# The first loads of a scan made steps of the stage before it, a tile scaled one unit later, two table loads moved

## The chip, the cores and the metric

The kernel runs on the 8 cores of one Trainium2 chip. Each core computes one of the 8 images, and the cores exchange nothing. The time is that of the slowest core, in microseconds (us), for one execution; before the change it was 2327.02 us (median of 3 runs, 2326.05 to 2336.22). The engines are PE (TensorE: matrix products; PEld its weight loads), DVE (VectorE), ACT (ScalarE), POOL (GpSimd) and SP (SyncE), which here only issues DMAs, all on one queue. Each engine has its own instruction stream, worked off in order; they meet at semaphores.

## The reference

An image of 64 x 64 positions and 192 channels goes through two layers. The first is a state-space block with a depthwise convolution, two scans, a gate and an MLP. The second splits the channels: the left half goes through three convolutions, the right half through a layer norm, a projection to 2 x 192 channels, a depthwise 3 x 3 convolution with SiLU, and a selective scan in four directions k over 4096 positions:

```
xr_n = _ln(xr, ln_g, ln_b)
xz = jnp.einsum('bhwc,ec->bhwe', xr_n, in_proj_w)
xi, z = (xz[..., :D_INNER], xz[..., D_INNER:])
xi = jax.nn.silu(_conv(xi, conv2d_w, conv2d_b, groups=D_INNER))
...
x_dbl = jnp.einsum('bkdl,kcd->bkcl', xs4, x_proj_w)
delta = jax.nn.softplus(jnp.einsum('bkrl,kdr->bkdl', dts, dt_proj_w) + dt_proj_b[None, :, :, None])
...
    h = jnp.exp(d_t[..., None] * A) * h + (d_t * u_t)[..., None] * b_t[:, :, None, :]
    return (h, jnp.einsum('bkdn,bkn->bkd', h, c_t))
...
ys = jnp.moveaxis(ys, 0, -1) + Ds[None, :, :, None] * xs4
```

The four directions are added, normalised, gated with silu(z) and projected; the input is added at the end. There are 192 channels with 16 states each, so 4 x 3072 recurrences of 4096 steps.

## The kernel before

**Stages.** A function `order` lists all steps (name, index, part) of the whole program, and each engine walks through that list and emits what it has to do for a step. So the list is the order of every engine's stream. Stage a and b are the first layer's projections and scans; c its gate and MLP; e the norm, projection and convolution of layer two's right half, in 8 strips of 512 positions (e.ln, e.inproj, e.conv); f prepares the scan's inputs; s is the scan; d, g and h (left half, sums, output) are woven into it.

**The middle stage's end.** Strip 7 of e is normalised (ACT: Ln and Exp for 1/sigma, DVE: product), projected on PE (4 products: two rows for the convolution, two for the gate z), and convolved. A late strip's half (96 channels) has 5 taps on PE (f32 products of 512 columns, each in two passes) and 4 multiply-adds on DVE, which then adds PE's part and raises the semaphore `half`; it counts to 16 in this stage, 2 a strip. Then ACT takes the SiLU of two strips at once and SP stores them to the DRAM tensor `xcd`.

**Stage f** has 16 indices p of two units each; p covers direction pair, 1024 positions and 96 channels. f.project computes the 38 rows of B, C and the step's factors (stored to `bcd`). f.steps: 4 products on PE, for each two passes of ACT from PSUM (Relu and Abs). f.soft: ACT's Exp and Ln over 1024 columns and an addition on POOL, that is the softplus, stored by SP to `dld`. f.drive: POOL multiplies it with the convolved row. f.rest splits the product into three bf16 parts (PE and ACT) and SP stores them to `ptd`. Before, the list has p = 0 wholly and the steps and softplus of p = 1 woven into the end of e; what is left of p = 1 and p = 2 to 15 is spread over slots of the scan (`streams`: list, first slot, last slot).

**The scan** has 384 units (direction k, 1024 positions c, 32 channels d, 8 channels by 16 states in two halves g), 96 a direction. A slot u works on unit u. SP loads its decay steps to a ring of 3 tiles `DE` (two units each, broadcast over 8 rows), the bf16 parts to `PT` (four units), the rows of B and C to `BRS` (24 units, 4 broadcast transfers of 128 x 1024 floats), and a "partner" tile `PA` for four units, which holds xs4 (for k = 0, 1) or the sum of another direction. PE expands the drive (`s_expand`), ACT makes the decay (`s_decay`: Exp with scale A, tile `SC`), DVE multiplies the drive with B and runs the recurrence (`TENSOR_TENSOR_SCAN`), POOL multiplies with C, PE sums over states into `PY`, to which it first adds the partner tile; ACT evacuates (`YS`). For the first 96 units ACT scales `PA` by D before PE uses it, in slot 4v + 1 for group v; PE uses it in slot 4v + 3. Rings bind them: the scan of unit w waits for POOL's product of unit w - 4, POOL's product of w for PE's sum of w - 3.

**The hand-over.** The scan's tiles lie where stage e had its image `YE`, weights and gate tiles. At slot 0 SP runs `X.take_over(sp, "e")`, which waits until all of stage e has been computed and stored, and then issues in one go: B and C rows (`fetch_bc`, 4 DMAs), two groups of bf16 parts (`fetch_pt`, 3 DMAs each), three decay-step tiles (`fetch_de`) and the first partner tile. Later ones are issued in slots: decay steps in each even slot, parts in each fourth, B and C rows of the next 24 units in slot 24n + 3 with the next partner tile right behind.

**Tables.** ACT needs a table loaded for its functions (ACT_TABLE_LOAD). In the set-up of the first layer's scan (`b_setup`) it loads that of exp and ln by hand in parts 1 and 3.

## Time and profile before

The profiled execution took 2336.22 us, the highest of the three; the span of its slowest core, core 7, is 2334.3 us.

| what | value |
|---|---|
| execution that was profiled | 2336.22 us |
| span of core 7 (others 2285.8 to 2321.7) | 2334.3 us |
| busy: PE, DVE, ACT, POOL | 1812.1, 1708.7, 1233.7, 1455.9 us |
| DMA, share of 16 engines; mean rate | 52.5%; 136 GB/s |
| mean granted clock of PE on core 7 | 0.872 |
| ACT's wait for partner tiles (13 times in all) | 70.0 us |
| ACT's longest wait for decay steps | 22.4 us |

A busy share is a mean over stages with different limits, so the stretches are read one by one. In a timeline a row that ends in brackets says how long the engine had been idle and which instruction released it. Start times count from the span's start.

### The profile page before, as it was taken

The page shows a single profiled execution, that of the slowest core. Times are in us where ns is not written, and L with a number is a line of the kernel's source. Part 1 is how long each engine was busy: PE and PEld are TensorE (multiplying, and loading weights), DVE is VectorE, ACT ScalarE, POOL GpSimd, SP SyncE. Part 2 cuts the span into 40 slices and gives each one's busy share as a digit, 9 for nine tenths or more (in the row PEclk, how much of TensorE's full clock was granted, in tenths as well). Part 3 has the DMA queues.
Part 4 walks back from the last instruction along what each step waited for, and adds up shares of the span by engine and source line. Part 5 has one row for each costly group of instructions (what it writes and reads, how often), then busy time and mean ns, then how long its engine had stood idle before and what let it go on. Part 6 is the DMA issues. An engine that isn't in the chain of part 4 may idle for free. (4 is left out here: it accounts for less than half of the span.)

```text
span 2334.3 us, 29858 instructions; the slowest of 8 cores (2285.8 to 2334.3 us)
## 1 busy us (share of the span) xinstructions
PE 1812.1 (78%) x9778; PEld 818.4 (35%) x9778; DVE 1708.7 (73%) x1460; ACT 1233.7 (53%) x2228; POOL 1455.9 (62%) x782
## 2 busy tenths in 40 slices
PE   6995999799998956777666666647887787685877
PEld 3554888644443322222211111112222222241525
DVE  3683666442244556988979999899999998998694
ACT  3554555323455647866756656545555544454452
POOL 1224777520110226977968888688988888887683
PEclk9997999999999978888877877767989998887678
DMA  3433444543221266666665665676565567669363
GB/s 97 130 129 103 126 126 127 156 143 107 68 75 52 67 137 155 175 163 166 170 149 144 166 162 147 174 168 144 139 159 151 136 160 175 156 156 195 82 156 86
DMA packets 172736, 319.79 MB, mean 137 GB/s; under 512 B 32124, under 2 KB 89704, under 8 KB 172584
## 3 DMA queue, kind: packets, MB, share of 16 engines
q1 hardware_dynamic: 172584, 317.88, 52.5%
q8 instruction: 81, 1.33, 0.3%
q14 instruction: 71, 0.58, 0.1%
HBM read 226.31 MB, written 91.49 MB: 136 GB/s over the span
## 5 line engine op out<-in xcount | busy, mean ns | idle before, releaser
L1919 POOL TENSOR_TENSOR SC<-SC,BRS 128x1024 f32<-128x1024 f32 x384 | 901.1, 2359 | 235.1 <-PE PY L714 131.0
L1761 DVE TENSOR_TENSOR_SCAN SC<-SC,CR,PU 128x1024 f32<-128x1024 f32 x245 | 575.0, 2347 | 79.0 <-ACT SC L1117 48.1
L714 PE MATMUL PU<-PTS,SELB 128*128 128x512 bf16 x658 | 234.8, 444 | 345.8 <-DVE SC L1761 321.6
L1117 ACT ACTIVATE SC<-SC,A 128x1024 f32<-128x1024 f32 x329 | 375.3, 1142 | 152.4 <-DMA SC<-dld 152.2
L1541 DVE TENSOR_TENSOR PU<-PU,BRS 128x1024 f32<-128x1024 f32 x329 | 398.0, 1210 | 52.9 <-PE PU L714 52.6
L714 PE MATMUL PY<-SC,CB 128*32 128x256 f32 x3072 | 281.6, 448 | 0.8 <-ACT YS L1117 0.8
L714 PEld LDWEIGHTS PU<-PTS,SELB 128*128 128x128 bf16 x658 | 53.0, 103 | 542.2 <-issue 534.5
L714 PE MATMUL PU<-RA,RB 128*128 128x64 f32 (+3 forms) x768 | 208.9, 418 | 15.9 <-DVE RA L1541 13.2
L1761 DVE TENSOR_TENSOR_SCAN SC<-SC,PU 128x1024 f32<-128x1024 f32 x84 | 192.1, 2287 | 36.9 <-ACT SC L1117 27.2
L714 PE MATMUL PB<-RA,PX 96*128 96x512 f32 x288 | 166.6, 668 | 0.6 <-ACT SC L1117 0.6
L1850 POOL TENSOR_TENSOR RB<-RA,RB 128x768 f32<-128x768 f32 x64 | 116.0, 1813 | 79.5 <-issue 67.3
L1117 ACT ACTIVATE RA<-PB 96x512 bf16<-96x512 f32 (+4 forms) x241 | 110.0, 465 | 89.7 <-PE PB L714 61.7
L714 PEld LDWEIGHTS PY<-SC,CB 128*32 128x32 f32 x3072 | 70.4, 117 | 219.9 <-issue 179.5
L714 PEld LDWEIGHTS PU<-RA,RB 128*128 128x128 f32 (+2 forms) x768 | 112.2, 189 | 96.0 <-issue 80.3
L1925 POOL TENSOR_TENSOR SC<-SC,BRS 128x1024 f32<-128x1024 f32 x55 | 129.6, 2356 | 16.4 <-ACT SC L1117 16.1
L1117 ACT ACTIVATE SC<-PB 128x512 f32<-128x512 f32 x110 | 61.2, 595 | 122.1 <-PE PB L714 87.8
L1544 DVE SCALAR_TENSOR_TENSOR T<-RA,V,T 128x512 f32<-128x512 f32 x96 | 82.1, 855 | 53.5 <-POOL T L1811 51.0
L1872 POOL TENSOR_TENSOR RA<-RA 128x1536 f32<-128x1536 f32 x8 | 27.4, 3428 | 145.4 <-DMA RA<-y0d 145.3
L714 PE MATMUL PB<-RA,RB 128*128 128x64 f32 (+2 forms) x484 | 111.9, 379 | 2.4 <-issue 2.4
L1117 ACT ACTIVATE RA<-PU 128x384 f32<-128x384 f32 (+2 forms) x194 | 74.6, 385 | 63.8 <-DVE PU L1541 43.5
L714 PE MATMUL PY<-PA,CB 128*128 128x256 f32 x144 | 61.9, 522 | 58.3 <-ACT YS L1117 50.7
L1811 POOL TENSOR_TENSOR T<-T,PX 128x512 f32<-128x512 f32 x24 | 33.6, 1402 | 117.5 <-ACT PX L1117 117.5
(298 smaller groups left out, 3105.0 us busy)
## 6 DMA issues: line engine op xcount, KB each, us to landing
SC<-dld SPq DMA_DIRECT2D x192, 512.0 KB, 5.7
BRS<-bcd SPq DMA_DIRECT2D x64, 512.0 KB, 9.4
PTS<-ptd SPq DMA_DIRECT2D x288, 64.0 KB, 4.3
ptd<-RA SPq DMA_DIRECT2D x22, 576.0 KB, 4.4
RA<-y0d SPq DMA_DIRECT2D x16, 768.0 KB, 6.2
yd<-YS SPq DMA_DIRECT2D x96, 128.0 KB, 4.0
tkd<-RB SPq DMA_DIRECT2D x32, 262.0 KB, 2.7
RA<-tkd SPq DMA_DIRECT2D x32, 262.0 KB, 3.4
```

The costliest lines, as they stand in the source:

```text
L714: return nc.tensor.matmul(out, w, x, start=start, stop=stop, skip_group_check=True)
L1117: return ac.activation(out, in_, f, **kw)
L1541: return v.tensor_tensor(out, a, b, op)
L1544: return v.scalar_tensor_tensor(out, a, s, b, op0, op1)
L1761: v.tensor_tensor_scan(h, a, x, 0.0 if first else K.CR[:, gi:gi + 1], MUL, ADD).then_inc(S["s_scan"], 1)
L1811: po.tensor_tensor(o, o, o8, ADD).then_inc(S["side"], 1)
L1850: po.tensor_tensor(K.MM[u % 2].rearrange("p (h t) -> p h t", h=6), K.EE[u % 2].rearrange("p (h t) -> p h t", h=6), K.GS[u % 2].unsqueeze(1 ...
L1872: po.tensor_tensor(K.Y0, K.Y0, K.Y1, ADD).then_inc(S["c_ysum"], 1)
L1919: po.tensor_tensor(K.HC[:, w % NHC, :], K.H[:, w % NH, :], K.BR[:, (w // 24) % NBR, 1, w % 2, :], MUL).then_inc(S["s_mulC"], 1)
L1925: po.tensor_tensor(K.H[:, w % NH, :], K.H[:, w % NH, :], K.BR[:, (w // 24) % NBR, 0, w % 2, :], MUL).then_inc(S["po_mul"], 1)
```

## The change

The three loads of slot 0 become a step `s.first` with three parts, which the list places behind e.conv(4, 8), e.conv(5, 8) and e.conv(6, 0). B and C rows are loaded in part 0, to a half of `BRS` that stage e no longer uses (`br(4 * 1024)` skips it); the first decay-step tile in part 1, behind `half` 12; part 2 holds the bf16 parts, two more decay-step tiles and the first partner tile in the order in which the scan uses them, behind the second gate tile's store. The full take-over of SP moves to slot 3, ahead of the next B and C rows. ACT waits for `half` 16 ahead of the first decay, DVE for the last in-projection ahead of the first scan. A partner tile of direction 0 or 1 waits for the stores of its own strips only.

Of stage f only p = 0's first unit stays in the stage (`opening`); the rest of p = 0 and p = 1 (`second`) goes to slots 0 to 5.5 of the scan, and the following stream starts in slot 2 in place of 0. The partner tile is scaled in slot 4v + 2 in place of 4v + 1. In `b_setup` the first table load moves ahead of the take-over wait, and the second goes away.

```diff
+        "s.first": [TURN] * 3,
...
-    chain = [[step for name in ("f.project", "f.steps", "f.soft", "f.drive", "f.rest") for step in drive
-              if step[:2] == (name, i)] for i in range(2)]
+    opening = [("f.project", 0, 0), ("f.project", 0, 1), ("f.steps", 0, 0), ("f.steps", 0, 1), ("f.soft", 0, 0),
+               ("f.soft", 0, 2)] + [("f.drive", 0, 0), ("f.rest", 0, 0), ("f.rest", 0, 1), ("f.rest", 0, 2)]
+    second = [step for step in drive if step[1] == 0 and step not in opening]
+    second = [step for name in ("f.steps", "f.soft", "f.drive") for step in second if step[0] == name] + \
+        [("f.steps", 1, q) for q in range(4)] + [("f.soft", 1, q) for q in range(4)] + \
+        [step for step in second if step[0] == "f.rest"] + \
+        [step for name in ("f.drive", "f.rest") for step in drive if step[:2] == (name, 1)]
...
-    streams = [(chain[1], 0, 4), (drive[:soon], 0, 16), (drive[soon:half], 16, 68), (drive[half:], 68, 160),
+    streams = [(second, 0, 5.5), (drive[:soon], 2, 16), (drive[soon:half], 16, 68), (drive[half:], 68, 160),
...
-    first += merged(mlp[mlp_end:], chain[0])
+    late = mlp[mlp_end:]
+    some = late.index(("e.conv", 6, 0))
+    late = merged(late[:some], opening) + late[some:]
+    for n, used in enumerate((("e.conv", 4, 8), ("e.conv", 5, 8), ("e.conv", 6, 0))):
+        late.insert(late.index(used) + 1, ("s.first", 0, n))
+    first += late
...
+        br(4 * 1024)
...
         if p == 1:
+            ac.preload_act_table_set("natural_log_exp_and_others")
             X.take_over(ac, "a")
-            ac.preload_act_table_set("natural_log_exp_and_others")
...
         if p == 3:
-            ac.preload_act_table_set("natural_log_exp_and_others")
...
             if u == 0:
+                ac.wait_ge(*X.at("half", 16, "e"))
                 s_decay(0)
...
-            if u % 4 == 1 and u // 4 < 24:
+            if u % 4 == 2 and u // 4 < 24:
...
+            if w == 0:
+                v.wait_ge(*X.at("e_p", 32))
...
-            sp.wait_ge(*X.at("xco", 32 * e_silus(7)))
+            sp.wait_ge(*X.at("xco", 32 * e_silus(2 * c + 1)))
...
+    def s_first(_, p):
+        if p == 0:
+            fetch_bc(0)
+        if p == 1:
+            sp.wait_ge(*X.at("half", 12, "e"))
+            fetch_de(0)
+        if p == 2:
+            sp.wait_ge(*X.at("zo1", 64))
+            fetch_pt(0)
+            fetch_de(1)
+            fetch_pt(1)
+            fetch_de(2)
+            fetch_partner(0)
...
-        if u == 0 and p == 0:
-            X.take_over(sp, "e")
-            fetch_bc(0)
-            for n in range(NPT):
-                fetch_pt(n)
-            for n in range(ND):
-                fetch_de(n)
-            fetch_partner(0)
...
+            if u == LAG:
+                X.take_over(sp, "e")
```

SP's queue at the hand-over, before and then after the change. `dld` holds decay steps, `zd` the gate, `xcd` convolved strips, `ptd` bf16 parts; `SC<-dld` is a decay-step tile of the scan and `BRS<-bcd` its B and C rows.

```order
L1962 DMA dld<-T0 96x1024
L1962 DMA dld<-T1 96x1024
L1962 DMA zd<-PTS 96x2x512
L1962 DMA xcd<-RB 96x1024 x2
L1962 DMA dld<-B2 96x1024
L1962 DMA dld<-X2 96x1024
L1962 DMA ptd<-RA 96x3x1024 x2
L1962 DMA xcd<-RB 96x1024 x2
L1962 DMA BRS<-bcd 128x1x1024 x4
L1962 DMA PTS<-ptd 32x1024 x6
L1962 DMA SC<-dld 128x1x1024 x3
L1962 DMA PA<-xcd 128x1x256
```

The same place of SP's stream after the change:

```order
L1973 DMA dld<-T0 96x1024
L1973 DMA BRS<-bcd 128x1x1024 x4
L1973 DMA zd<-PTS 96x2x512
L1973 DMA ptd<-RA 96x3x1024
L1973 DMA xcd<-RB 96x1024 x2
L1973 DMA SC<-dld 128x1x1024
L1973 DMA PTS<-ptd 32x1024 x3
L1973 DMA SC<-dld 128x1x1024
L1973 DMA PTS<-ptd 32x1024 x3
L1973 DMA SC<-dld 128x1x1024
L1973 DMA PA<-xcd 128x1x256
L1973 DMA xcd<-RB 96x1024 x2
```

The scan's loads stood behind the last store `xcd<-RB`; now B and C rows stand behind the first decay store, and all the others ahead of that last store. Three stores `dld` of p = 0 and 1 and one `ptd` are no longer ahead of them.

ACT at the hand-over, before and after, from the last SiLU (`RB<-RB`) on. `SC<-SC,A1` is a decay of the scan; rows with `V` are f.steps, `PX<-PX` an Exp and with `ONE` a Ln of f.soft.

```order
L1117 ACT_TABLE_LOAD
L1117 ACTIVATE RB<-RB 96x2x1024
L1340 ACT_TABLE_LOAD
L1117 ACTIVATE SC<-SC,A1 128x1024
L1117 ACTIVATE T0<-PB2 128x512
L1117 ACTIVATE SC<-SC,A1 128x1024
L1117 ACTIVATE T1<-PB0 128x512
L1117 ACTIVATE XT<-PB1,V 96x512 x2
L1117 ACTIVATE PX<-RA 96x1024
L1117 ACTIVATE PX<-PB2 96x512
L1117 ACTIVATE XT<-PB0,V 96x512 x2
L1117 ACTIVATE SC<-SC,A1 128x1024
```

The same place of ACT's stream after the change:

```order
L1126 ACT_TABLE_LOAD
L1126 ACTIVATE RB<-RB 96x2x1024
L1348 ACT_TABLE_LOAD
L1126 ACTIVATE SC<-SC,A1 128x1024
L1126 ACTIVATE T1<-PB0,V 96x512
L1126 ACTIVATE PX<-PB0,V 96x512
L1126 ACTIVATE T1<-PB1,V 96x512
L1126 ACTIVATE PX<-PB1,V 96x512
L1126 ACTIVATE SC<-SC,A1 128x1024
L1126 ACTIVATE PX<-PX 96x1024
L1126 ACTIVATE PX<-PX,ONE 96x1024
L1126 ACTIVATE B2<-PB2,V 96x512
```

Between the first decays there are now the step and softplus passes of p = 0's second unit and of p = 1, which before stood ahead of the SiLU.

ACT at group 1 of the scan, before and after. `PA<-PA` is the scaling of the partner tile; the decay behind it is that of unit 7 before, and of unit 8 after.

```order
L1117 ACTIVATE SC<-SC,A1 128x1024
L1117 ACTIVATE CR<-SC 128x1
L1117 ACTIVATE B2<-PB0,V 96x512
L1117 ACTIVATE RA<-PB0,V 96x512
L1117 ACTIVATE PA<-PA,DV0 128x256
L1117 ACTIVATE XI<-XI 96x1024
L1117 ACTIVATE SC<-SC,A1 128x1024
L1117 ACTIVATE CR<-SC 128x1
```

The same place of ACT's stream after the change:

```order
L1126 ACTIVATE SC<-SC,A1 128x1024
L1126 ACTIVATE CR<-SC 128x1
L1126 ACTIVATE PX<-PX,ONE 96x1024
L1126 ACTIVATE YS<-PY 128x256
L1126 ACTIVATE PA<-PA,DV0 128x256
L1126 ACTIVATE B2<-PB2,V 96x512
L1126 ACTIVATE RA<-PB2,V 96x512
L1126 ACTIVATE SC<-SC,A1 128x1024
L1126 ACTIVATE CR<-SC 128x1
```

The scaling stood ahead of the decay of unit 7; now it stands behind it, and behind the evacuation `YS` of the group before.

## Rows read from the trace of the kernel before

**Rows 1.** Busy time by stretch; then granted clock, DMA share, GB/s

```profile
800.00:840.00 40.00, 37.63 (x91) 14.11 (x89) 38.81 (x36) 26.50 (x35) 21.09 (x8) 1.00 0.28 84
840.00:868.00 28.00, 4.81 (x10) 2.21 (x11) 1.24 (x2) 5.59 (x5) 0.00 (x0) 0.57 0.92 186
868.00:912.00 44.00, 27.82 (x95) 9.95 (x93) 24.13 (x14) 29.93 (x48) 25.60 (x11) 0.83 0.65 150
912.00:948.00 36.00, 27.60 (x131) 10.02 (x132) 30.98 (x19) 35.27 (x60) 30.74 (x14) 0.92 0.51 149
```

**Rows 2.** Timeline of DVE: start, length, what, [idle before, releaser]

```profile
805.78 8.24 DVE L1544 SCALAR_TENSOR_TENSOR RB<-SC,V,RB 96x512 f32<-96x512 f32 x3
...
815.23 2.31 DVE L1544 SCALAR_TENSOR_TENSOR RB<-SC,V,RB 96x512 f32<-96x512 f32 x3
...
839.11 0.68 DVE L1541 TENSOR_TENSOR RB<-RB,PU 96x512 f32<-96x512 f32 x1
...
868.00 2.29 DVE L1761 TENSOR_TENSOR_SCAN SC<-SC,PU 128x1024 f32<-128x1024 f32 x1 [2.53 <-ACT SC L1117]
```

**Rows 3.** Timeline of ACT, last strips to first decay

```profile
799.02 0.63 ACT L1117 ACTIVATE SC<-SC 96x512 f32<-96x512 f32 x1
...
822.48 1.04 ACT L1117 ACTIVATE RA<-RA 96x1024 f32<-96x1024 f32 x1
823.43 1.13 ACT L1117 ACTIVATE XI<-XI,ONE 96x1024 f32<-96x1024 f32 x1
824.47 1.13 ACT L1117 ACTIVATE RA<-RA,ONE 96x1024 f32<-96x1024 f32 x1
...
841.22 1.91 ACT L1117 ACTIVATE RB<-RB 96x2048 f32<-96x2048 f32 x1
...
866.82 1.15 ACT L1117 ACTIVATE SC<-SC,A 128x1024 f32<-128x1024 f32 x1 [22.38 <-DMA SC<-dld]
```

**Rows 4.** Timeline of the DMA queue of SP, the scan's first loads

```profile
844.24 4.55 SPq L1962 DMA_DIRECT2D BRS<-bcd  x4
...
857.32 2.65 SPq L1962 DMA_DIRECT2D SC<-dld  x3
```

**Rows 5.** Timeline of DVE: scans of units 7, 16, 31, 55, 59, 79

```profile
912.82 2.29 DVE L1761 TENSOR_TENSOR_SCAN SC<-SC,PU 128x1024 f32<-128x1024 f32 x1 [12.52 <-ACT SC L1117]
...
947.83 2.29 DVE L1761 TENSOR_TENSOR_SCAN SC<-SC,PU 128x1024 f32<-128x1024 f32 x1 [0.96 <-ACT SC L1117]
...
1011.06 2.35 DVE L1761 TENSOR_TENSOR_SCAN SC<-SC,CR,PU 128x1024 f32<-128x1024 f32 x1 [6.42 <-ACT SC L1117]
...
1105.83 2.35 DVE L1761 TENSOR_TENSOR_SCAN SC<-SC,CR,PU 128x1024 f32<-128x1024 f32 x1 [4.45 <-ACT SC L1117]
...
1124.06 2.35 DVE L1761 TENSOR_TENSOR_SCAN SC<-SC,CR,PU 128x1024 f32<-128x1024 f32 x1 [3.03 <-ACT SC L1117]
...
1210.26 2.35 DVE L1761 TENSOR_TENSOR_SCAN SC<-SC,CR,PU 128x1024 f32<-128x1024 f32 x1 [13.66 <-ACT SC L1117]
```

**Rows 6.** Timeline of ACT, the partner tile scaled at unit 31

```profile
1008.53 0.51 ACT L1117 ACTIVATE PA<-PA,DV 128x256 f32<-128x256 f32 x1 [7.30 <-DMA PA<-xcd]
```

**Rows 7.** Timeline of PE in the last strips

```profile
814.88 8.80 PE L714 MATMUL PU<-SC,BRS 96*96 96x512 f32 x20 [0.23 <-DVE RB L1541]
```

**Rows 8.** Groups of ACT, 868 to 948 us: busy us, mean ns

```profile
L1117 ACT ACTIVATE T<-PB,V 96x512 f32<-96x512 f32 x8 | 5.5, 684 | 0.6 <-PE PB L714 0.6
```

**Rows 9.** Timeline of all engines where the first scan is set up

```profile
191.43 1.28 ACT L1176 ACT_TABLE_LOAD   x1 [6.38 <-DVE RB L1541]
...
195.79 2.93 PE L714 MATMUL PU<-RA,RB 128*128 128x384 f32 x4 [13.23 <-DVE RA L1541]
```

**Rows 10.** DMA issues, 990 to 1003 us: count, KB, us to landing

```profile
SC<-dld SPq DMA_DIRECT2D x2, 512.0 KB, 15.7
```

**Rows 11.** Timeline of the DMA queue of SP, decay steps behind the partner tile

```profile
994.55 1.21 SPq L1962 DMA_DIRECT2D SC<-dld  x1
```

More of the change, by code:

```diff
@@ L227, in order @@
     soon, half = drive.index(("f.rest", 2, 5)) + 1, drive.index(("f.rest", 7, 5)) + 1
-    follow = [[(name, 1, q) for q in range(4)] for name in ("f.steps", "f.soft")]
-    chain[0][12:12], chain[0][10:10] = follow[1], follow[0]
-    chain[1] = [step for step in chain[1] if step not in follow[0] + follow[1]]
-    streams = [(chain[1], 0, 4), (drive[:soon], 0, 16), (drive[soon:half], 16, 68), (drive[half:], 68, 160),
+    streams = [(second, 0, 5.5), (drive[:soon], 2, 16), (drive[soon:half], 16, 68), (drive[half:], 68, 160),
                (listed(Order.left_half), 176, 310)]
@@ L2309, in sync_steps @@
           "d.begin": d_begin, "d.load": d_load, "d.conv3": d_conv3, "e.begin": e_begin, "e.conv": e_conv, "e.image": e_image,
-          "e.inproj": e_inproj, "f.project": f_project, "f.soft": f_soft, "f.rest": f_rest, "s": s_slot,
+          "e.inproj": e_inproj, "f.project": f_project, "f.soft": f_soft, "f.rest": f_rest, "s.first": s_first, "s": s_slot,
           "g.load": g_load, "h.load": h_load, "h.rest": h_rest, "h.final": h_final}
```

## The prediction, made before the changed kernel was run

> **What bounds the kernel now.** I read the spans of the cores first: they spread over 48 us but all pass through the same stages, so the argument is made on the slowest. Then the busy time by stretch [rows 1]. The reader is to see one hole: from 840 to 868 us TensorE works 4.81 us of 28, VectorE 1.24, GpSimd nothing, while the DMA engines are 92% busy at 186 GB/s. This is where the middle stage hands over to the scan. Ahead of it TensorE is full (37.63 of 40); behind it ScalarE works 29.93 of 44 and 35.27 of 36 us.
>
> The timelines of the engines say what the hole waits for. VectorE ends the last convolution at 839.11 + 0.68 = 839.8 and starts the first scan at 868.00 [rows 2], 28.2 us later. ScalarE ends its last SiLU at 843.13 and idles 22.38 us for the decay tile [rows 3]. SyncE issues the scan's first loads only behind the stage's last store: B and C rows at 844.24, decay steps not before 857.32 [rows 4]. So 3.3 us are ScalarE's tail, 23.7 us transfers that nothing needs to start so late, and 1.2 us the first decay.
>
> Third, the starts of the scans on VectorE. Of 96 units in direction 0 most follow each other at 3.5 to 3.6 us; the long gaps come before units 7, 31, 55, 59 and 79, with VectorE waiting 12.52, 6.42, 4.45, 3.03 and 13.66 us for a decay from ScalarE [rows 5]. ScalarE is stuck there in front of the scaling of the partner tile, whose transfer stands behind four of B and C rows, 2.1 MB (7.30 us at unit 31 [rows 6]).
>
> **The change part by part.** The sum is made on the profiled execution: 2336.22 us, span 2334.3, the highest of three runs whose median is 2327.02. What is taken off there is taken off the median.
>
> *When the convolutions end.* From the last strip's normalisation (ScalarE's Exp ends at 799.65 [rows 3]) to 839.8 are 40.1 us, and TensorE is its limit. A product of 512 columns takes 8.80 / 10 = 0.88 us (two passes each [rows 7]). Four step products (3.5 us) and one of the two output units (two such products and four in bf16 of one pass, which I put at half a pass or 0.22 us: 2.6 us) leave this stretch: 6.1 us. Ahead of it four evacuations by ScalarE leave the way to the Exp: 4 x 0.58 = 2.3 us (0.684 less an overlap of 0.10 [rows 8]), and about 1 us that they waited for TensorE. Against that TensorE now stands some 1.7 us in front of the first output unit, since GpSimd's product for it comes only after two passes behind the Exp. About 2.5 us more come from VectorE, which before ended last and not TensorE: three multiply-adds took 8.24 us beside a burst of four GpSimd passes and 2.31 us without [rows 2], there are two bursts, and two of the eight passes stay. Sum 6.1 + 3.3 - 1.7 + 2.5 = 10.2: the convolutions end near 829.6. Bounds: 4 us (if TensorE only trades waits) to 14 us (VectorE alone: seven pieces of 3.5 us from 796, with 4 us for the two GpSimd passes, would end at 825).
>
> The Trainium skill (SBUF — State Buffer, Who interferes with whom) calls the port pair of VectorE and GpSimd an exclusive lock, so the loser blocks for a whole instruction. The two rows above agree. By the same rule, if the scans fell under it, the six GpSimd passes that move into the scan would hold VectorE up (rival f). The rows speak against that: a scan takes 2.29 us at 868.00 with GpSimd idle [rows 2] and 2.29 at 947.83 [rows 5], where GpSimd is busy 30.74 of 36 us [rows 1].
>
> *From there to the first scan.* The loads are now steps of the stage: B and C rows go out behind the first decay store (near 801), decay steps, partials and partner tile behind the store of strips 4 and 5 (near 815). ScalarE still has SiLU 1.91, table load 1.28 and decay 1.15 [rows 3, 9]: the first scan at 829.6 + 4.4 = 834.0, 34 us earlier. What covers the loads is the convolution of strips 5 to 7. The cover is thin: B and C 2.1 MB, decay steps 1.6, partials and partner 0.5, and the stores between them 2.1 make 6.3 MB, at 186 GB/s 34 us, so all of it lands only near 835; but the first decay needs only some 5 MB of it (828). If the cover fails, 1 to 5 us come back.
>
> Waits that are added: SyncE waits for half 12 and for the second gate store, behind it stand the partials, the partner tile and the store of strips 6 and 7, which nobody needs soon; ScalarE for half 16, with nothing but decays behind it; VectorE for in-projections that are long done; SyncE's take-over at slot 3, whose conditions are met by then. I take them at 0, at most 1 us.
>
> *What comes back.* The work taken out of the stage now runs in slots 0 to 5 on ScalarE: 12 evacuations x 0.58 = 7.0, three Exp at 0.95 and three Ln at 1.04 (distance of successive starts [rows 3]) = 6.0, one copy of 0.95 with four of half the width = 2.9; together 15.9 us. Before, ScalarE worked 29.93 + 35.27 = 65.2 us in the 80 us from 868 to 948, unit 16 starting at 947.83 [rows 1, 5]; of its 14.8 idle us 12.5 were the partner tile's. Now it has 81.1 us of work and is the bound itself. With 3 us of small waits unit 16 starts at 834 + 84 = 918: 30 us earlier. The stall at unit 7 is gone in this: ScalarE comes to that tile only after 45 us of own work, near 878, and its transfer, issued near 865 and about 15 us on its way (as the loads in [rows 10]), costs at most 2 us there, part of the 3. Bounds: no wait at all gives 33 us; if ScalarE were busy only 80% of the time, 81.1 / 0.8 = 101 us and 13 us earlier. Before, beside the tile's wait, it was busy 96% there, so I stay near 30.
>
> GpSimd gets six passes of 2.4 us more in these slots, 56.3 + 14 = 71 us of 84 [rows 1]: not the bound. TensorE has room.
>
> *Partner tile one unit later.* ScalarE issues one more decay before it waits, so each stall shrinks by up to one unit, 3.6 us, unless the next pair's decay steps, in the same queue, are as late. At unit 31 they go out at 994.55 and take 15.7 us [rows 10, 11], so they land at 1010.3, 1.8 us after the tile's 1008.53; that leaves 3.2. Behind unit 16: 31 gives 3.2, 55 and 79 3.6 each, 59 2.9, four small ones 1.7: 15 us. Bounds 4 (the decay loads as late as the tile) and 19. TensorE needs the scaled tile one slot later still, after GpSimd's product, so the shift costs it nothing, at most 0.4 us a group.
>
> *Tables.* The load at 191.43 stands between the wait for VectorE and the first pass [rows 9]; ahead of the wait it is hidden in 6.38 us of idleness: 1.3 us. The second load removed there lies beside TensorE's product, which waited for VectorE: 0, at most 1.3. The Trainium skill (ScalarE: Activation LUTs, What ACT_TABLE_LOAD costs) gives 1283 ns for a load and 1380 ns more for a drain at each switch. The row has the first, and the next activation starts 10 ns behind it; with the drain the gain would be 2.7 and the total 1.4 larger.
>
> *Sum.* 30 + 15 + 1.3 = 46 us: 2336.2 becomes 2290, the median 2281. The scan goes at its own pace behind unit 96, so the shift should reach the end whole.
>
> **The rivals.**
> (a) The scan's start does not hold its lead: interleaved waits of ScalarE, TensorE and GpSimd in slots 0 to 16 pull ScalarE to 80%. For it: the order of the three engines is fixed and GpSimd's lag is long. Against it: 35.27 of 36 us [rows 1]. 13 + 15 + 1.3 = 29: 2298.
> (b) The wait moves from the tile to the next decay steps: 30 + 4 + 1.3 = 35, 2292; with a late hand-over (4 us instead of 10.2) 2298. For it: both stand in one queue behind the same 2 MB. Against: 55 and 79, where decays ran without a DMA wait right behind the tile.
> (c) Better: the convolutions end at VectorE's 825 and ScalarE is packed: 37 + 18 + 1.3 = 56, 2271 or below.
> (d) No change: the loads, though issued earlier, share the stage's DMA queue so that its stores come late by as much; then only small gains, 2320. Against: 0.28 of the DMA is used from 800 to 840 [rows 1].
> (e) Slower: the scaled tile now comes right ahead of TensorE's use. If TensorE stood for it in each of the 24 groups and the wait went through GpSimd to VectorE, each would cost up to one scaling and one unit, 4 us, 96 in all less the 31 gained: 2392. It decides from 1.3 us a group (31 / 24). Against: in the rows TensorE's sum waits for GpSimd's product, 2.4 us behind the scan, and the scaling is done by then.
> (f) GpSimd's six moved passes hold up the scans on VectorE, as its bursts held up the convolutions: 6 x 2.4 = 14 us back, 32, 2295. Against: the two scans of 2.29 us, beside a resting and a busy GpSimd.
>
> **How the numbers follow.** Forecast (2271 to 2290) 0.52, (a) 0.17, (b) 0.12, (c) 0.09, (d) 0.04, (e) 0.04, (f) 0.02. Low end 2264, inside (c); high end 2302, past (a), (b) and (f). About 0.5% (12 us) is what a measurement of this kernel tells from no change: faster 0.92, same 0.04, slower 0.04.
>
> **What would show it.** First scan near 834 (830 to 839), convolution end near 830; ScalarE over 90% busy in the first 80 us of the scan; unit 16 near 918; no DMA wait of ScalarE at the first decay; gaps before units 8, 32, 56, 80 in place of 7, 31, 55, 79, each 3 to 4 us shorter. Wrong if unit 16 starts after 930, if the gaps keep their size, or if from unit 96 on the lead shrinks by over 5 us.

## The result

The changed kernel takes 2298.69 us (median), the kernel before, run beside it, 2331.62. The ratio is 0.9859 with a 95% interval of 0.9819 to 0.9900, that is 33 us less (23 to 42 of 2327). 46 were forecast. The median lies in the range of 2264 to 2302, but above the forecast's own band (2271 to 2290), at the 2298 with which rivals (a) and (b) were priced.

| what (profiled executions) | before | after |
|---|---|---|
| execution; span of core 7, the slowest in both | 2336.22; 2334.3 us | 2286.15; 2284.0 us |
| spans of the cores; their mean | 2285.8 to 2334.3; 2308.4 us | 2255.3 to 2284.0; 2271.2 us |
| busy: PE, DVE, ACT, POOL | 1812.1, 1708.7, 1233.7, 1455.9 us | 1805.8, 1697.7, 1234.9, 1453.9 us |
| ACT's waits for partner tiles | 70.0 us, 13 times | 27.0 us, 6 times |
| ACT's longest wait for decay steps | 22.4 us | 9.2 us |

The busy times are equal to 0.7%: all of the difference is waiting. Core 7 by itself gained 50.3 us, the mean of the eight 37.2, and the medians 33. That gap matters below.

Busy time by stretch after, on core 7 (columns as in [rows 1]: length, PE, PEld, DVE, ACT, POOL, granted clock, DMA share, GB/s):

```profile
800.00:836.00 36.00, 32.41 (x79) 12.10 (x77) 24.82 (x33) 17.00 (x18) 3.40 (x2) 1.00 0.78 189
836.00:880.00 44.00, 33.69 (x95) 12.62 (x96) 21.37 (x13) 39.85 (x64) 25.65 (x11) 0.84 0.51 115
880.00:924.00 44.00, 36.71 (x149) 12.29 (x147) 33.86 (x20) 40.24 (x65) 42.81 (x19) 0.84 0.64 191
924.00:954.00 30.00, 21.81 (x110) 6.66 (x110) 27.96 (x17) 26.82 (x46) 30.00 (x14) 0.94 0.68 181
```

The hole of 28 us is gone [rows 1]: the transfers that filled it now run beside the convolutions (DMA 0.78 busy instead of 0.28). Behind it ScalarE is 80.1 of 88 us busy, the fullest engine of the first 16 units, as forecast. In the second of these stretches GpSimd is fuller (42.81 of 44 us), but there a scan waits for it only once, by 0.42 us, and else for ScalarE.

VectorE from the last convolution to the first scan, which answers to [rows 2]:

```profile
829.65 0.68 DVE L1550 TENSOR_TENSOR RB<-RB,PU 96x512 f32<-96x512 f32 x1 [0.80 <-PE PU L723]
831.28 1.23 DVE L1550 TENSOR_TENSOR PU<-PU,BRS 128x1024 f32<-128x1024 f32 x1 [0.94 <-PE PU L723]
836.11 2.29 DVE L1772 TENSOR_TENSOR_SCAN SC<-SC,PU 128x1024 f32<-128x1024 f32 x1 [3.60 <-ACT SC L1126]
```

And the queue of SyncE with the first loads, which answers to [rows 4]:

```profile
801.17 3.60 SPq L1973 DMA_DIRECT2D BRS<-bcd  x4
...
815.80 0.52 SPq L1973 DMA_DIRECT2D SC<-dld  x1
...
820.87 1.23 SPq L1973 DMA_DIRECT2D PTS<-ptd  x3
...
824.80 0.58 SPq L1973 DMA_DIRECT2D PA<-xcd  x1
```

The convolutions end at 830.3 (forecast 829.6). B and C rows and the first decay steps go out where they were forecast; the bf16 parts and the partner tile go 5 to 10 us later than that, as SyncE waits 4.5 us for the parts' own store. The first scan waits for ScalarE and for no transfer. But it starts at 836.11, not 834.0. ScalarE in that time:

```profile
812.99 1.91 ACT L1126 ACTIVATE RB<-RB 96x2048 f32<-96x2048 f32 x1
814.91 1.28 ACT L1348 ACT_TABLE_LOAD   x1
830.42 1.28 ACT L1126 ACT_TABLE_LOAD   x1 [14.22 <-DVE RB L1550]
831.71 1.91 ACT L1126 ACTIVATE RB<-RB 96x2048 f32<-96x2048 f32 x1
833.64 1.28 ACT L1348 ACT_TABLE_LOAD   x1
834.93 1.15 ACT L1126 ACTIVATE SC<-SC,A 128x1024 f32<-128x1024 f32 x1
```

Behind the first late SiLU the exp and ln tables are loaded, so the second has to load its own again, and that load stands behind the wait of 14.22 us for VectorE, not in it.

The next table is made of the starts of all scans, as means over the eight cores, and holds the experiments as well. The first scan's start contains everything ahead of the scan and differs by up to 3 us between runs of one order; the lengths behind it are steadier.

| kernel | first scan | units 0 to 16 | 16 to 96 | 96 to the last |
|---|---|---|---|---|
| before | 862.5 | 80.7 | 318.0 | 1005.3 |
| after | 834.1 | 85.9 | 307.5 | 1002.1 |
| e1, shift alone | 861.0 | 77.3 | 304.2 | 1002.3 |
| e2, hand-over alone | 833.0 | 91.4 | 319.7 | 1000.6 |
| e3, no exp load | 830.3 | 85.8 | 307.9 | 1002.8 |
| e4, partner ahead | 832.4 | 85.8 | 304.7 | 1026.2 |
| e5, broadcasts spread | 831.3 | 85.8 | 292.9 | 986.0 |
| e6, chain in stage | 839.4 | 75.7 | 301.3 | 998.4 |
| e7, steps stretched | 831.1 | 85.0 | 309.8 | 1005.4 |
| e8, gap filled | 836.1 | 82.6 | 312.7 | 1003.2 |
| e9 = e6 + e5 | 840.9 | 71.6 | 291.5 | 987.5 |
| e10 = before + e5 | 861.4 | 74.6 | 299.8 | 985.5 |
| e11 = e3 + e5 + e7 | 832.1 | 82.0 | 291.4 | 984.2 |
| e12 = e9 + stretch | 842.2 | 70.4 | 291.4 | 982.3 |

So the change gains 28.4 us up to the first scan, gives 5.2 back in the first 16 units, and gains 10.5 up to unit 96 and 3.2 behind it: 36.9 us.

### The profile page after: what moved, and what is told of

It is laid out like the page before. It is cut to its first block and busy times, and to the rows that moved or that the text cites. A ratio compares the mean times of both kernels' runs of the same rounds, so it can differ in the third digit from the quotient of the medians.

```text
span 2284.0 us, 29860 instructions; the slowest of 8 cores (2255.3 to 2284.0 us)
## 1 busy us (share of the span) xinstructions
PE 1805.8 (79%) x9778; PEld 808.8 (35%) x9778; DVE 1697.7 (74%) x1460; ACT 1234.9 (54%) x2227; POOL 1453.9 (64%) x782
## 5 line engine op out<-in xcount | busy, mean ns | idle before, releaser
L1126 ACT ACTIVATE SC<-SC,A 128x1024 f32<-128x1024 f32 x329 | 375.2, 1142 | 122.4 <-DMA SC<-dld 122.2
L1772 DVE TENSOR_TENSOR_SCAN SC<-PU,CR,SC 128x1024 f32<-128x1024 f32 x43 | 100.1, 2328 | 5.0 <-POOL SC L1936 2.5
```

Source lines behind the costliest of these rows:

```text
L1126: return ac.activation(out, in_, f, **kw)
L1772: v.tensor_tensor_scan(h, a, x, 0.0 if first else K.CR[:, gi:gi + 1], MUL, ADD).then_inc(S["s_scan"], 1)
```

## The experiments

Every ratio is to the kernel before on the same chip.

**e1 and e2: the two halves of the change.** e1 is the kernel before with

```diff
-            if u % 4 == 1 and u // 4 < 24:
+            if u % 4 == 2 and u // 4 < 24:
```

> The kernel before with one edit of the change alone: the partner tile is scaled one unit later. Theory: the scans' waits ahead of units 7, 31, 55, 59 and 79 (2.3 to 13.5 us each in the kernel before) become waits of 3 to 4 us less ahead of units 8, 32, 56 and 80; first scan and its gaps to unit 6 as before (868.0 on core 7), the lead at unit 96 is 8 to 15 us, the time falls by 8 to 15 us, ratio 0.994 to 0.997. Rival (the wait only moves to the decay tiles, or is given back by unit 96): less than 4 us, ratio 0.998 to 1.000.

Measured: 0.9882 (0.9821 to 0.9944), some 27 us (13 to 42). That is more than the 8 to 15 expected, and so is the lead at unit 96 in the table, 18.6 us. e2 is the changed kernel with that line turned back:

> The changed kernel with the partner tile scaled where the kernel before scales it. Theory (the parts add up): first scan at 836 and unit 16 at 924 on core 7 as in the changed kernel, the long waits again ahead of units 7, 31, 55 and 79, a lead of 20 to 25 us over the kernel before at unit 16 and the same at unit 96, so 8 to 15 us slower than the changed kernel: ratio 0.989 to 0.992. Rival (the shift did nothing and the whole gain is the hand-over's): ratio as that of the whole change, 0.986, with no lead lost between units 24 and 96 against the changed kernel.

Measured: 0.9930 (0.9902 to 0.9959), some 16 us, so 16 slower than the changed kernel, just past the 15 expected. From unit 0 to 96 the shift gives 17.2 us alone (398.7 to 381.5, table) and 17.7 beside the hand-over (411.1 to 393.4): there the parts add, and in e1 the waits stand ahead of units 32, 56 and 80 as foreseen. (The two ratios add up to 43 us against 33; their intervals are too wide to tell.) The hand-over alone brings the first scan 28 to 30 us forward and loses 12.4 of it by unit 96. Its lead at unit 16 is 18.8, under the 20 to 25 expected. It is the weaker half by its net, which the forecast had the other way round (30 against 15).

**e3: the table load in the chain.**

```diff
-            if i >= EARLY:
+            if i == 7:
                 ac.preload_act_table_set("natural_log_exp_and_others")
```

> The changed kernel without the load of the exp and ln tables behind the first of the two late SiLUs (ScalarE at 814.91 in the changed kernel), so that the second SiLU finds its own table. Theory: the load of 1.28 us at 830.42 goes, the first scan starts 1.3 us earlier (834.8 on core 7 instead of 836.1), and, as ScalarE's work bounds the first 16 units, unit 16 too, near 923.0; the time changes by about 1 us, which the times cannot tell: ratio 0.985 to 0.987. Rival: unit 16 is set by GpSimd or TensorE and stays at 924.3 with the first scan earlier; or the load comes at another place of the same chain and the first scan stays at 836.1.

ScalarE in e3, last two SiLUs to the first decay:

```profile
806.03 1.91 ACT L1126 ACTIVATE RB<-RB 96x2048 f32<-96x2048 f32 x1
823.48 1.91 ACT L1126 ACTIVATE RB<-RB 96x2048 f32<-96x2048 f32 x1 [15.54 <-DVE RB L1550]
825.41 1.28 ACT L1348 ACT_TABLE_LOAD   x1
826.71 1.15 ACT L1126 ACTIVATE SC<-SC,A 128x1024 f32<-128x1024 f32 x1
```

The load ahead of the second SiLU is gone, and on every core the first scan follows the end of the convolutions by 4.50 us instead of 5.77 or 5.78, with no change in the 16 units behind it (85.8). The ratio, 0.9844 (0.9803 to 0.9885), can't tell 1.3 us, the trace can. The Trainium skill (ScalarE: Activation LUTs, What ACT_TABLE_LOAD costs) gives 1283 ns for a load and 1380 ns more for a drain at each switch. Here the removal gave 1.28 us, so no drain stood in this chain; the measurement decides.

**e4 and e5: what the waits behind the shift are.** On core 7 after the change the partner tile still holds ScalarE up, by 5.91 and 11.65 us ahead of units 32 and 80 (compare [rows 6]):

```profile
983.79 0.51 ACT L1126 ACTIVATE PA<-PA,DV 128x256 f32<-128x256 f32 x1 [5.91 <-DMA PA<-xcd]
...
1172.43 0.51 ACT L1126 ACTIVATE PA<-PA,DV 128x256 f32<-128x256 f32 x1 [11.65 <-DMA PA<-xcd]
```

e4 issues its load ahead of the broadcasts of B and C:

```diff
+            if u % 4 == 3 and (u + 1) // 4 in PARTNERS:
+                fetch_partner((u + 1) // 4)
             if u % 24 == LAG and u // 24 + 1 < NU // 24:
                 fetch_bc(u // 24 + 1)
...
-            if u % 4 == 3 and (u + 1) // 4 in PARTNERS:
-                fetch_partner((u + 1) // 4)
```

> The changed kernel with the partner tile's load issued ahead of the eight broadcasts of B and C in the one unit of every 24 in which both are issued (the next 24 units' B and C used to go first). Theory: the waits left ahead of units 32, 56 and 80 (3.8, 5.8 and 8.0 us on core 7; 13 us in sum as a mean over the cores) are the partner tile queued behind these broadcasts, and go; the lead from unit 24 to unit 96 grows by 9 to 17 us, and the waits ahead of units 296, 320 and 344 shrink too: ratio 0.978 to 0.982. Rival (the DMA engines are filled by the broadcasts whatever the order, so that the next decay or input tile is late instead): under 4 us, ratio 0.984 to 0.987, with waits ahead of units 30 to 34, 54 to 58 and 78 to 82 that name another tile.

Measured: 0.9931 (0.9902 to 0.9960), so 17 us slower than the changed kernel. At the same place ScalarE waits little for the partner tile, and then for the next decay tile:

```profile
1152.54 0.51 ACT L1126 ACTIVATE PA<-PA,DV 128x256 f32<-128x256 f32 x1 [2.79 <-DMA PA<-xcd]
...
1161.43 1.15 ACT L1126 ACTIVATE SC<-SC,A 128x1024 f32<-128x1024 f32 x1 [6.96 <-DMA SC<-dld]
```

That is the rival: 2.8 us gained from unit 16 to 96. The loss was in neither expectation: 24 us behind unit 192, in steps of 1.5 to 4.4 us at units 200, 224, 248 and so on, every 24. There the partner tile's load must wait for TensorE to be done with the tile before, and now holds the broadcasts up in SyncE's queue, with decay tiles behind them. SyncE in the changed kernel ahead of unit 248 (243 starts at 1739.52), then in e4 (1737.78):

```profile
1738.84 2.77 SPq L1973 DMA_DIRECT2D BRS<-bcd  x4
1744.39 0.34 SPq L1973 DMA_DIRECT2D PA<-yd  x1
1744.78 5.90 SPq L1973 DMA_DIRECT2D SC<-dld  x2
```

```profile
1740.53 0.34 SPq L1973 DMA_DIRECT2D PA<-yd  x1
1740.97 3.42 SPq L1973 DMA_DIRECT2D BRS<-bcd  x4
1744.44 3.42 SPq L1973 DMA_DIRECT2D SC<-dld  x2
```

Against the scans the burst leaves 3.9 us later (3.19 behind the start of unit 243 instead of 0.68 ahead of it), with two decay tiles at its heels, and for the next of these ScalarE waits ahead of unit 248 in e4:

```profile
1755.27 1.15 ACT L1126 ACTIVATE SC<-SC,A 128x1024 f32<-128x1024 f32 x1 [6.43 <-DMA SC<-dld]
```

Order in the queue is not the cure; the burst is the cause. e5 takes it apart:

```diff
-            if u % 24 == LAG and u // 24 + 1 < NU // 24:
-                fetch_bc(u // 24 + 1)
+            if u % 24 in (4, 8, 12, 16) and u // 24 + 1 < NU // 24:
+                fetch_bc(u // 24 + 1, [u % 24 // 4 - 1])
```

(the second argument picks one of the four broadcasts).

> The changed kernel with the four broadcasts of the next B and C (2.1 MB, issued back to back in one unit of 24) issued singly in units 4, 8, 12 and 16 of the 24. Theory: the waits that the shift left ahead of units 32, 56 and 80 are the DMA engines' backlog behind this burst, whichever tile stands next in the queue, as the run with the partner tile ahead showed (partner wait 2.8 instead of 11.7 us, then 7.0 us for a decay tile); with 0.5 MB at a time the sum of these waits (13 us as a mean over the cores) falls below 5, and the waits ahead of units 152, 296, 320 and 344 (2 to 5 us each) shrink as well: 12 to 22 us off the changed kernel, ratio 0.976 to 0.981. Rival (what counts is the volume: the engines are behind all through the first 96 units, so that four small delays add up to the one): within 4 us of the changed kernel, ratio 0.984 to 0.988.

Measured: 0.9712 (0.9684 to 0.9741), 34 us less than the changed kernel, more than the 12 to 22 expected. SyncE and ScalarE ahead of unit 80, core 7:

```profile
1151.40 1.07 SPq L1973 DMA_DIRECT2D PA<-xcd  x1
1152.51 0.54 SPq L1973 DMA_DIRECT2D SC<-dld  x1
1153.15 0.53 SPq L1973 DMA_DIRECT2D ptd<-RA  x1
1153.79 0.59 SPq L1973 DMA_DIRECT2D BRS<-bcd  x1
```

```profile
1159.65 0.51 ACT L1126 ACTIVATE PA<-PA,DV 128x256 f32<-128x256 f32 x1 [2.02 <-DMA PA<-xcd]
```

No core has a gap of over 1.3 us left ahead of units 32, 56 or 80; 14.6 us come from units 16 to 96 and 16.1 from behind. What was underestimated is the rest of the scan, where the burst's delay was spread over units 152, 272, 296, 320 and 344. On core 7 ScalarE's waits for decay tiles fall from 122.2 to 78.1 us and those for partner tiles from 27.0 to 6.2. A broadcast itself lands sooner; the page's DMA issues (count, KB, us to landing) after the change and in e5:

```profile
BRS<-bcd SPq DMA_DIRECT2D x64, 512.0 KB, 10.0
```

```profile
BRS<-bcd SPq DMA_DIRECT2D x64, 512.0 KB, 7.0
```

The Trainium skill (DMA: Bandwidth & Descriptors, Queues, rings and completion order) says that each DMA engine takes the descriptors of a ring in order. e4 and e5 agree: ahead of unit 80 the wait of 11.65 us behind the 2.1 MB becomes one of 2.79 us for the partner tile and 6.96 for a decay tile when the order is swapped, and 2.02 when the broadcasts go singly.

**e10: was the shift only a plaster on the burst?** e5's edit on the kernel before:

> The kernel before with the broadcasts of B and C issued singly and nothing else changed. Theory: the waits of the kernel before ahead of units 31, 55, 59 and 79 (20 us in sum as a mean over the cores) are the backlog of the burst too, and go without the later scaling; those ahead of units 152, 296, 320 and 344 as well: no lead at unit 16, 20 to 28 us at unit 96, 38 to 48 at the end, ratio 0.980 to 0.984. Rival (the partner tile asked for one unit too soon is late by itself, burst or not): waits of 2 us or more are left ahead of units 31, 55 and 79, and the ratio is 0.986 to 0.992.

Measured: 0.9840 (0.9787 to 0.9893). Ahead of units 31, 55 and 79 no core waits over 1.4 us without the shift, which rules the rival out; 1.6 to 2.9 us are left ahead of unit 59 on five cores, and up to 3.4 ahead of units 19 and 27 on some. So most of the partner tile's lateness was the burst: spreading takes 18.2 us from units 16 to 96, the shift (e1) 13.8, both with the hand-over (e5) 25.1. Unexpectedly the first 16 units also got 6.1 us shorter: the wait ahead of unit 7, 9.6 us before as a mean over the cores, is gone (0.2), as the first burst of the scan had stood ahead of that unit's tile.

**e6: is the moved work part of the gain?** The opening steps are left in the stage, as before; only the early loads remain (the last part of them behind the first unit's last store):

```diff
-    streams = [(second, 0, 5.5), (drive[:soon], 2, 16),
+    streams = [(chain[1], 0, 4), (drive[:soon], 0, 16),
...
-    late = merged(late[:some], opening) + late[some:]
-    for n, used in enumerate((("e.conv", 4, 8), ("e.conv", 5, 8), ("e.conv", 6, 0))):
+    late = merged(late, chain[0])
+    for n, used in enumerate((("e.conv", 4, 8), ("e.conv", 5, 8), ("f.rest", 0, 2))):
```

> The changed kernel with the opening steps of the column projections left where the kernel before has them, all of the first pair within the convolution stage, and the first loads early (the partials' load then stands behind the third strip's store). Theory: TensorE and ScalarE do the work at one place or the other, so the convolutions end some 8 to 10 us later (838 to 840 instead of 830 on core 7) and the first 16 units take some 8 us less (80 instead of 88): the lead at unit 16 is within 4 us of the changed kernel's, ratio 0.984 to 0.988. What gave the gain is then the early loads, and the moved work is neutral. Rival (the moved work itself brings the gain, since it leaves TensorE's critical stretch and costs ScalarE nothing): lead at unit 16 smaller by 8 us or more, ratio 0.989 to 0.992.

Measured: 0.9801 (0.9759 to 0.9842), not slower than the change (the intervals overlap) and by the trace 14.8 us faster at the end of the scan. The stage on core 7:

```profile
800.00:840.70 40.70, 37.20 (x91) 14.06 (x89) 35.30 (x31) 28.59 (x36) 18.95 (x8) 1.00 0.72 197
```

TensorE has there what [rows 1] show (x91 products). Runs of e6's order (e6, e9, e12) start the first scan at 840.8 on average, those of the changed order (after, e2, e4, e5, e7) at 832.4, those of the order before (before, e1, e10) at 861.6. So the early loads give 20.8 us and the moved chain 8.4. In return the first 16 units take 85.9 instead of 75.7, and 85.8 instead of 71.6 with the broadcasts spread: the moved chain costs 10 to 14 us there and brings 8.4. Both expectations missed on that side: by these lengths it is a small loss, too small for the ratios to show. From unit 16 to 96 e6 leads by 6.2 more; with the broadcasts spread that difference is 1.4 (e9 and e5), so it was the backlog again.

**e7 and e8: can the first 16 units be relieved?** e7 stretches the following stream:

```diff
-(drive[:soon], 2, 16), (drive[soon:half], 16, 68)
+(drive[:soon], 3, 20), (drive[soon:half], 20, 68)
```

> The changed kernel with the column projections' third pair of steps stretched over units 3 to 20 instead of 2 to 16 (and the pairs behind it over 20 to 68 instead of 16 to 68). Theory: ScalarE bounds the first 16 units (80 of 88 us busy on core 7), so that each us of its work that moves behind unit 16 shortens them: some 9 us of 40 move, unit 16 starts 5 to 9 us earlier; behind it GpSimd is the bound (30.0 of 30.0 us from 924 to 954 in the changed kernel), so by unit 32 between 0 and 5 us of it are left: ratio 0.984 to 0.987. Rival (the waits in the order of TensorE's queue set these units, not ScalarE's sum): unit 16 within 2 us of the changed kernel.

Measured: 0.9851 (0.9816 to 0.9886). The first 7 units get 3.5 us shorter (43.7 against 47.2), and the eighth 3.2 longer, since ScalarE comes to the second partner tile before it has landed behind the first burst (core 7):

```profile
882.76 0.51 ACT L1126 ACTIVATE PA<-PA,DV 128x256 f32<-128x256 f32 x1 [4.65 <-DMA PA<-xcd]
```

Counted from the first scan, unit 16 is where the rival had it, but not by the rival's cause: at unit 16 ScalarE waits once more, 3.3 to 4.1 us on every core, for a decay tile. e8 moves five steps into ScalarE's 14.22 us of idleness:

```diff
+    moved = [("f.steps", 0, 2), ("f.steps", 0, 3), ("f.soft", 0, 1), ("f.soft", 0, 3), ("f.drive", 0, 1)]
...
+    for step, used in zip(moved, (2, 4, 5, 6, 7)):
+        late.insert(late.index(("e.conv", 6, used)) + 1, step)
```

> The changed kernel with five steps of the second direction of the first pair (two of steps, two of soft, one of drive) moved from units 0 and 1 into the convolutions of strip 6, where ScalarE stands idle for 14.2 us and GpSimd longer. Theory: TensorE is the bound there and gets 1.9 us more, so the convolutions end 2 us later (832 on core 7); ScalarE's 4.7 us and GpSimd's 7 us leave the first 16 units, where ScalarE is the bound, so that they take 4 to 7 us less: unit 16 starts 2 to 5 us earlier than in the changed kernel, ratio 0.983 to 0.986. Rival (the chain of these steps, each waiting for the other engine in a queue in order, holds up the convolutions): the convolutions end 5 us later or more, unit 16 no earlier.

Measured: 0.9873 (0.9823 to 0.9923). The convolutions end 3.7 us later, not 1.9 (first of the last five additions to the last of them 21.05 us on core 7, 17.38 after the change), the first 16 units are 3.3 us shorter, and unit 16 starts within 1.3 us of where it did. The gap of ScalarE was no free room. The two step products come out of TensorE's full stretch (1.7 us), and a moved pass of GpSimd (818.61 to 821.02) runs beside VectorE's last multiply-adds, which take 4.29 us here and 2.31 after the change:

```profile
818.85 4.29 DVE L1557 SCALAR_TENSOR_TENSOR RB<-SC,V,RB 96x512 f32<-96x512 f32 x3
```

Why units 16 to 96 then take 5.2 us more stays open.

**e9, e11 and e12: towards a better version.** e9 has the edits of e5 and e6:

> Both edits together: the column projections' opening steps left in the convolution stage, and the broadcasts of B and C issued singly. Theory: in the run with the steps left in the stage the tile that stood behind the first burst made ScalarE wait 7.1 us at unit 8 on core 7; with the burst gone these come on top of the 5 us that it led the changed kernel by at unit 16, so unit 16 leads the kernel before by 31 to 36 us as a mean over the cores (26 with the broadcasts spread alone), and nothing of it is lost behind: ratio 0.964 to 0.969. Rival (the lead of the run with the steps in the stage was less time behind the same backlog, which spreading has removed already): lead at unit 16 within 2 us of 26, ratio 0.970 to 0.973.

Measured: 0.9681 (0.9653 to 0.9710). The first 16 units take 71.6 us, the lead at unit 16 is 30.7, a little under the 31 to 36 expected, and it holds. e11 has those of e3, e5 and e7:

> The changed kernel with three edits: the broadcasts issued singly, no exp and ln load behind the first late SiLU, and the third pair of steps stretched over units 3 to 20. Theory: stretched alone, the steps' gain went into a wait of 4.6 us for the partner tile at unit 8 (core 7), which stood behind the burst, and 3.9 us for a decay tile; without the burst unit 16 comes 4 to 8 us sooner after the first scan than with the broadcasts spread alone (where the first 16 units lose 5 us against the kernel before), and the first scan 1.3 us sooner: lead at unit 16 of 31 to 35 us, ratio 0.965 to 0.969. Rival (GpSimd bounds the units from 16 to 32, so what ScalarE gives up early is given back there): lead at unit 32 within 2 us of that with the broadcasts spread alone (31 us), ratio 0.970 to 0.973.

Measured: 0.9690 (0.9655 to 0.9725). The first 16 units are 3.8 us shorter than in e5 (4 to 8 expected), the lead at unit 16 is 29.0 (31 to 35 expected), and the lead at unit 32 is 35.2 instead of 30.6, which is not the rival's. e12 is e9 with e7's stretch:

> The kernel with the opening steps left in the stage and the broadcasts issued singly, and the third pair of steps stretched over units 3 to 20 as well: as the candidate for the best version. Theory: ScalarE has 4 to 6 us less in the first 7 units, which get shorter by as much (33.0 us as a mean over the cores without the stretch); but GpSimd, which idles half of that time (7.1 busy of 15.4 us and 10.9 of 20.0 on core 7 from the first scan) and is full from 880 to 946 (36.0 of 36.0 and 30.0 of 30.0), then starts its passes later, so that at unit 24 no more than 2 us are left: ratio 0.965 to 0.970, no different from without the stretch. Rival (GpSimd's full stretch is no bound, the scans only run beside it): 4 us or more are left at unit 96, ratio 0.962 to 0.966.

Measured: 0.9682 (0.9644 to 0.9720), no different from e9. Core 7 of e9, then of e12, in stretches of equal length from the first scan:

```profile
844.60:860.00 15.40, 13.01 (x30) 4.93 (x30) 12.00 (x7) 14.45 (x23) 7.07 (x3) 0.89 0.38 126
860.00:880.00 20.00, 15.26 (x64) 5.48 (x65) 14.02 (x9) 18.02 (x31) 10.86 (x5) 0.91 0.55 162
880.00:916.00 36.00, 26.60 (x122) 9.33 (x122) 29.12 (x18) 31.87 (x53) 36.00 (x17) 0.95 0.65 181
```

```profile
840.00:855.40 15.40, 11.64 (x25) 4.30 (x26) 13.22 (x8) 10.42 (x16) 7.06 (x3) 0.67 0.57 184
855.40:875.40 20.00, 19.24 (x90) 6.90 (x88) 15.96 (x10) 18.31 (x33) 9.95 (x5) 1.00 0.56 144
875.40:911.40 36.00, 25.82 (x115) 8.41 (x114) 28.49 (x18) 29.81 (x48) 36.00 (x16) 0.91 0.65 164
```

ScalarE is relieved in the first row (10.42 against 14.45 busy), but the first 7 units take 32.5 us as a mean against 33.0, where 4 to 6 less were expected. Up to unit 15 e12 is 4.4 us ahead, counted from the first scan, and it loses 3.3 of them at unit 16 alone, where ScalarE waits 2.9 to 4.5 us for a decay tile on every core (core 7):

```profile
907.31 1.15 ACT L1123 ACTIVATE SC<-SC,A 128x1024 f32<-128x1024 f32 x1 [4.31 <-DMA SC<-dld]
```

e7 and e11 have this wait too, e5 and e9 do not: it comes with the stretch. So the ratio came out as expected, but the cause that was expected, GpSimd's full third row, is not shown. e9 and e12, some 74 us under the kernel before, are the fastest versions measured; which of the two, and whether e11 is slower, the intervals don't tell.

## Why the prediction was right or wrong

*When the convolutions end: right on core 7's clock, by luck; the gain is mis-sized.* 829.6 forecast, 830.3 on core 7, 9.5 us earlier than before. But a lead of 1.9 us stood there ahead of the last strips already, 1.3 of it the tables'. The stretch itself, from the eighth addition before the end to the last, takes 47.1 us instead of 54.6 as a mean of the cores: 7.5 less, not 10.2. The earlier normalisation gives 2.8 of them where 3.3 were counted, and the work behind it 4.7 where 6.9 were (6.1 - 1.7 + 2.5). TensorE is the limit after the change: VectorE waits 0.80 us for it at the last.

*From there to the first scan: mis-sized.* The step that left something out is "SiLU 1.91, table load 1.28 and decay 1.15": there are two table loads, one on either side of the SiLU, as the list of ScalarE's stream after the change, given ahead of the forecast, already has them. 5.78 us instead of 4.4, 1.28 of it shown by e3. No transfer is waited for at the first decay, so the cover of the loads held.

*"34 us earlier": mis-sized, the largest term.* On core 7 it was 31.9, short by the 0.7 and 1.4 us of the two steps above; as the mean of the eight cores it was 28.4. The 868.00 of [rows 2] is core 7's, the latest of all; the mean before is 862.5, and 861.6 over three runs. To take that core's start as what the change removes counted chance as gain: 3.5 us between 31.9 and 28.4.

*What comes back: the bound right, the waits mis-sized.* Units 0 to 16 take 88.2 us on core 7 and 85.9 as a mean, against 84; before 79.8 and 80.7. ScalarE's work is 80.1 us (81.1 forecast), so the count of the moved work held, but its idle time is 8 us and not 3. Half of it stands in these rows, between units 3 and 10 (ScalarE, core 7):

```profile
860.24 1.08 ACT L1126 ACTIVATE RA<-PB 96x512 bf16<-96x512 f32 x2 [2.88 <-PE PB L723]
...
890.10 0.68 ACT L1126 ACTIVATE X<-PB,V 96x512 f32<-96x512 f32 x1 [1.25 <-PE PB L723]
```

There TensorE itself had waited for ScalarE, 5.12 us up to 857.41, with the next unit's expansion queued behind. That is rival (a) in small: ScalarE at 91%, not at the 80% it was priced with, and unit 16 at 924.3, between the forecast's 918 and the 930 that would have made it wrong. So at unit 16 the lead is 23.6 us on core 7 and 23.2 as a mean, not 30. Up to there the choice of the core does not matter: the 6.3 missing on core 7 are 0.7 and 1.4 ahead of the scan and 4.2 in these units. What the step did not ask is whether the moved work is worth moving: by e6's lengths it is not.

*Partner tile one unit later: the sum right on core 7, its parts not, and mis-sized for the kernel.* The waits moved from units 31, 55 and 79 to 32, 56 and 80, as forecast; those ahead of units 7 and 59 are gone. From unit 16 to 96 core 7 gained 14.8 us (15 forecast), the eight cores 10.5 on average. But the gaps did not shrink by 3 to 4 us each: on core 7 VectorE's wait of 6.42 us became 3.97, 4.45 became 5.89 and 13.66 became 8.08; as means 3.85 became 3.76, 4.07 became 3.11 and 9.98 became 6.79. That core 7's sum met the forecast is luck. And the slowest core's waits stood for all: ahead of unit 79 it waited 13.66 us, the others 8.09 to 10.60.

*Tables: right.* VectorE at the two passes between which ScalarE's first pass with the tables stands, before and after, core 7:

```profile
190.72 0.56 DVE L1541 TENSOR_TENSOR RB<-RB,V 128x384 f32<-128x384 f32 x1 [16.06 <-DMA RB<-tkd]
194.58 0.56 DVE L1544 SCALAR_TENSOR_TENSOR RA<-RB,RA 128x384 f32<-128x384 f32 x1 [3.30 <-ACT RA L1117]
```

```profile
190.45 0.56 DVE L1550 TENSOR_TENSOR RB<-RB,V 128x384 f32<-128x384 f32 x1 [15.90 <-DMA RB<-tkd]
193.03 0.56 DVE L1553 SCALAR_TENSOR_TENSOR RA<-RB,RA 128x384 f32<-128x384 f32 x1 [2.02 <-ACT RA L1126]
```

3.86 us become 2.58: 1.28 us, as forecast. It is part of the first scan's lead in the table.

*The sum.* 30 + 15 + 1.3 were forecast at unit 96; 38.4 came on core 7, and 33.6 as the mean of the cores. Core 7 lacks the 6.3 us up to unit 16 and the tables' 1.3, which its lead there already holds. The choice of the core matters behind unit 16: 14.8 against 10.5 up to unit 96, and 11.3 against 3.2 behind it, where the forecast had nothing. That the time fell into the range is in part luck: its upper part was drawn out to 2302 for rivals (a), (b) and (f), and of these only (a) came about, in small.

*The rivals.* (c) did not come about, as TensorE held the convolutions beyond VectorE's 825. (b) is true of the queue, though not of this edit: e4 shows that the decay tiles stand as late as the partner tile behind the burst, but the shift by itself gave 17 us (e1). (d) and (e) did not occur: nothing was lost behind unit 96, and TensorE's waits for the scaled tile left no trace in the gaps. (f) neither: the first scan takes 2.29 us with GpSimd idle and the fifteen behind it 2.29 each, with GpSimd busy beside them. The Trainium skill (SBUF — State Buffer, Who interferes with whom) says that a VectorE instruction with at most one input in SBUF, outside the two-port modes, does not contend with GpSimd; these scans, whose second input lies in PSUM, agree.

*What was not seen at all:* that the burst of B and C, which [rows 6] and [rows 10] already showed (15.7 us for a decay tile behind it), is worth as much as the whole change: 37 us alone (e10, 25 to 50) and 34 on top of it (e5), against 33 (23 to 42). The prediction took the burst as given and the waits behind it as the partner tile's.

## What to carry to other kernels

A sum made on the slowest core of one execution counts that core's chance waits as gain (50.3 us there, 37.2 as a mean); take the waits as means over the cores. Where a tile is late, ask what stands ahead of it in the queue before moving its consumer: splitting four back-to-back broadcasts over sixteen units gave as much as scaling the tile later and loading early together, and swapping the order in the queue only moved the wait. Work taken out of a full stretch is only worth moving if the stretch it goes to isn't full: 8.4 us gained at the hand-over cost 10 to 14 behind it.

## What the runs showed of the hardware

Four broadcasts of 512 KB issued back to back land after 8.7 to 10.0 us each (medians of the cores), singly after 7.0 to 7.4, and ScalarE's waits for decay and partner tiles fall with them, by 65 us in sum on core 7. Three multiply-adds of VectorE take 8.24 us beside four passes of GpSimd [rows 2], 4.29 beside one (e8) and 2.31 alone. An automatic table load takes the wait of the activation that needs it: at 830.42 it started only when VectorE's result was there, after 14.22 idle us in which it could have run; a load placed by hand ahead of the wait ran in the idle time (core 7, ScalarE, after the change):

```profile
184.69 1.28 ACT L1183 ACT_TABLE_LOAD   x1
191.17 0.52 ACT L1126 ACTIVATE RA<-RB 128x384 f32<-128x384 f32 x1 [5.20 <-DVE RB L1550]
```
